# A 512-step recurrence on one core: x loaded through GpSimd's queue, rows of 1 KB, another prologue

## The chip, the core and the metric

The kernel runs on one core of a Trainium2 chip. A core has TensorE (PE, matrix products, with its weight loads listed apart as PEld), VectorE (DVE), ScalarE (ACT), GpSimd (POOL) and SyncE (SP). They run side by side and meet at semaphores. The metric is device microseconds of one launch; less is better.

## The reference: what is computed

The input x has 4 batches of 512 tokens of 256 features, cond is 4 x 256. Two layers, each with a residual:

```python
ys  = cond / sqrt(256)
d   = rsqrt((ys*ys) @ (w0*w0) + 1e-8)
x2  = x + ((x * ys) @ w0) * d            # per batch
xp  = x2 @ Wx + b                        # 4 x 512 x 256
h   = cond
for t in range(512):                     # strictly one after another
    h = tanh(xp[:, t] + h @ Wh)
    out[:, t] = x2[:, t] + h
```

All is in float32. The 512 steps depend on each other: a step is a product of the 4 x 256 state with a 256 x 256 matrix and a tanh.

## The kernel before, in words

Features lie on partitions, so the state of one step is two halves of 128 partitions by 4 columns (one per batch), in `h_t`. The 512 tokens are cut into 32 blocks of L = 16. One turn of a loop, `turn` (L297 on PE, L410 on DVE, L448 on ACT), does the 16 steps of one block, here called s = 0 to 15. Each engine has its own loop with its own register.

A step on PE is `recurrence` (L284): sixteen small products (two halves of the input k, two of the output, four column tiles of 32), each recorded twice because float32 takes two passes, so 32 records. They add h @ Wh to `z_all` in PSUM, into which `seed` (L367, DVE) has put xp + b of the whole block before, once for the even steps and once for the odd ones. ACT then does two tanh (L453), one for each half, and PE may go on. Even and odd steps take the four quarters in another order, so that ACT's first half starts while PE does the second.

While ACT works, PE has a gap, and into the gap of each step goes one piece of other work, chosen by s (L304 to L328): at s = 0 the transposition of the next block's x rows (`transpose_x`, L216), at s = 5 and 6 the product with w0, at s = 7 the transposition of finished output rows (`transpose_out`, L219), at s = 9 and 10 the product with Wx, and at all others a product of zeros with 512 columns that nobody reads (`stream_zeros(FILL)`, L211). DVE does the elementwise work of the neighbouring blocks (scaling, adding, copying out of PSUM).

SP loads and stores the blocks. A block of x or of the output is 64 tokens by 256 features. It lies in `x_rows` and `out_rows` as 128 partitions (two feature halves) by 128 columns, so it is moved by two DMAs of 64 rows of 512 bytes, and one transposition on PE turns it all. SP's loop computes its DRAM addresses in registers; its last turns are written out. The thresholds of the waits are computed from the loop's register: `i * L + s + 1` for the state (L290), `2 * i + 1 + s` for the seed (L301).

Before the loop stands a prologue: load the weights (w0 and Wx from ACT, Wh from POOL), transpose cond, square w0, sum the energy, take its inverse square root on POOL (L204), and bring the first block through both layers with whole-array products (L233). PE fills its waits there with zeros products as well.

Of the kernel before, what the change touches and what calls it, by code (L numbers as in the profile page):

```python
# [7 lines left out]
ALU = mybir.AluOpType  # L8
ACT = mybir.ActivationFunctionType

P = 128
# [7 lines left out]

L = 16  # L20

WINDOW = 1
# [9 lines left out]


def build_cond_residual_rnn(nc, x, cond, w0, wx, wh, bias, out):
# [3 lines left out]
    HL = L // 2  # L38
    N = B * L
    PAD = (WINDOW - 1) * B  # L40
    SLOT = WINDOW * B
    SLOTS = L // 2
    assert HALVES == 2 and D == HALVES * P and T == BLOCKS * L and L % 4 == 0 and BLOCKS >= 4
    assert HALVES * N == P and SLOTS * SLOT <= BANK
    assert X_TRANSPOSE < LINEAR[0] and LINEAR[-1] < OUT_TRANSPOSE < HL < INPUT[0] and INPUT[-1] < L - 2

    ctx = ExitStack()
    with ctx:
# [26 lines left out]
        x_rows = sb("x_rows", [P, 2, P])  # L75
# [5 lines left out]
        h_t = sb("h_t", [P, HALVES, PAD + L * B])  # L81
        sum_t = sb("sum_t", [P, HALVES, B, L])
        out_rows = sb("out_rows", [P, P])
# [7 lines left out]
        xt_ps, out_ps = rows_ps[:, 0:P], rows_ps[:, P:2 * P]  # L91
# [13 lines left out]
        x_loaded = sem("x_loaded")  # L105
        zeros_set = sem("zeros_set")
        h_cleared = sem("h_cleared")
# [12 lines left out]
        z_opened = sem("z_opened")  # L120

        z_ready = [sem("z0_ready"), sem("z1_ready")]
        h_ready = [sem("h0_ready"), sem("h1_ready")]
        z_seeded = sem("z_seeded")
        x_transposed = sem("x_transposed")
        x_t_ready = sem("x_t_ready")
        xs_ready = sem("xs_ready")
        lin_summed = sem("lin_summed")
        lin_ready = sem("lin_ready")
        x2_ready = sem("x2_ready")  # L130
        x2_kept = sem("x2_kept")
        input_summed = sem("input_summed")
        sum_ready = sem("sum_ready")
# [11 lines left out]
        def token_rows(dram, t0, half):  # L145
            return dram[:, bass.ds(t0, L), half * P:(half + 1) * P]
# [7 lines left out]
        def _(sp):  # L154
            def load_rows(slot, t0, loaded):
                for half in range(HALVES):
                    sp.dma_start(x_rows[half * N:(half + 1) * N, slot, :], token_rows(x, t0, half)).then_inc(loaded, DMA)  # L157

            def store_rows(t0):
                for half in range(HALVES):  # L160
                    sp.dma_start(token_rows(out, t0, half), out_rows[half * N:(half + 1) * N, :]).then_inc(out_stored, DMA)
# [4 lines left out]
            load_rows(0, L, x_loaded)  # L166

            def load(i):
# [313 lines left out]
```

## Time and profile before

| what | value |
|---|---|
| median of 3 runs | 378.52 us (378.06 to 379.08) |
| the profiled execution's own time | 376.24 us |
| its span (first to last instruction) | 374.1 us |
| PE busy | 358.5 us, 96% |
| ACT busy | 157.1 us, 42% |
| DVE busy | 90.5 us, 24% |
| POOL busy | 3.7 us, 1% |
| DMA | 5.14 MB, 14 GB/s on the mean |

The busy share of PE says little: the zeros products fill its gaps. What counts is the time from one tanh to the next. In the timeline a row with "x32" merges 32 instructions; the bracket at its end says how long the engine had been idle before, and what released it.

### The profile page before, as it was taken

The numbers are of one execution on the slowest core, as the hardware profiler recorded it, in microseconds if no ns is written. First come the engines' busy times: TensorE is split into PE (matmuls) and PEld (weight loads), VectorE is DVE, ScalarE is ACT, GpSimd is POOL, SyncE is SP. The second block draws the span as 40 slices with busy tenths as digits, with TensorE's granted clock in tenths as the row PEclk, the third lists the DMA queues.
The fourth block names the chain that finished last, engine by engine and source line by source line (L and its number), as shares of the span: only waits on it lengthen the run. The fifth ranks groups of instructions, "written<-read, shape, count | busy, mean of one in ns | idle before, by whom it ended". The sixth has DMA issues, their size and how long they took to land.

```text
span 374.1 us, 41613 instructions
## 1 busy us (share of the span) xinstructions
PE 358.5 (96%) x18895; PEld 241.1 (64%) x18895; DVE 90.5 (24%) x433; ACT 157.1 (42%) x1026; POOL 3.7 (1%) x13
## 2 busy tenths in 40 slices
PE   6979999999999999999999999999999999999995
PEld 3667666666666666666666666666666666666663
DVE  2212122122212212221221222122122212212221
ACT  1223444444444444444444444444444444444442
POOL 3000000000000000000000000000000000000000
PEclk9999999999999999999999999999999999999999
DMA  3000000000000000000000000000000000000000
GB/s 99 11 4 9 14 12 9 14 14 11 11 14 12 9 14 14 11 11 14 12 10 14 14 11 11 14 11 11 14 14 10 11 14 11 11 14 14 10 4 14
DMA packets 9749, 5.14 MB, mean 14 GB/s; under 512 B 844, under 2 KB 9680, under 8 KB 9744
## 3 DMA queue, kind: packets, MB, share of 16 engines
q1 hardware_dynamic: 9120, 4.27, 4.0%
q10 hardware_dynamic: 544, 0.52, 0.4%
q0 software_dynamic: 80, 0.26, 0.2%
q8 instruction: 5, 0.08, 0.1%
HBM read 2.95 MB, written 2.10 MB: 14 GB/s over the span
## 4 chain that ended last, share of the span: by engine, by line
PE 95%; issue 2%; DMA 1%; SPq 0%; DVE 0%; ACT 0%; DVEq 0%
PE z_all L224 60%; PE idle_ps L211 19%; PE lin_ps L224 5%; PE input_ps L224 4%; PE rows_ps L216 2%; PE rows_ps L219 2%; DMA x_rows<-in_x_dram 1%; PE input_ps L233 1%; PE lin_ps L233 1%; SPq L157 0%; ACT h_t L453 0%; SPq L163 0%; DVE sum_t L364 0%; DVE out_rows L377 0%; DVE z_all L373 0%
## 5 line engine op out<-in xcount | busy, mean ns | idle before, releaser
L224 PEld LDWEIGHTS z_all<-h_t,wh_sb 128*32 128x32 f32 x16384 | 200.8, 112 | 120.1 <-ACT h_t L453 102.4
L224 PE MATMUL z_all<-h_t,wh_sb 128*32 128x4 f32 x16384 | 246.8, 178 | 8.0 <-issue 2.3
L453 ACT ACTIVATE h_t<-z_all 128x4 f32<-128x4 f32 x1024 | 155.6, 174 | 210.8 <-PE z_all L224 209.7
L211 PE MATMUL idle_ps<-zeros 128*32 128x512 bf16 x331 | 128.4, 392 | 0.0
L373 DVE TENSOR_TENSOR z_all<-input_ps,bias_t 128x64 f32<-128x64 f32 x66 | 15.3, 233 | 143.3 <-ACT h_t L453 140.9
L352 DVE TENSOR_TENSOR lin_t<-lin_ps,demod 128x128 f32<-128x128 f32 x33 | 9.6, 292 | 117.2 <-PE lin_ps L224 115.3
L211 PEld LDWEIGHTS idle_ps<-zeros 128*32 128x32 bf16 x331 | 33.4, 102 | 1.1 <-issue 0.8
L224 PE MATMUL lin_ps<-xs_t,w_sb 128*32 128x64 f32 x1024 | 27.5, 226 | 0.0
L224 PE MATMUL input_ps<-x_next,wx_sb 128*32 128x64 f32 x1024 | 26.8, 223 | 0.0
L364 DVE TENSOR_TENSOR sum_t<-x_now,h_t 128x32 f32<-128x32 f32 x130 | 21.6, 207 | 5.1 <-issue 5.1
L224 PEld LDWEIGHTS lin_ps<-xs_t,w_sb 128*32 128x32 f32 x1024 | 18.8, 112 | 0.0
L224 PEld LDWEIGHTS input_ps<-x_next,wx_sb 128*32 128x32 f32 x1024 | 18.2, 113 | 0.0
L359 DVE COPY x_now<-x_next 128x64 f32<-128x64 f32 x65 | 12.7, 195 | 4.5
L216 PE MATMUL rows_ps<-ident,x_rows 128*128 128x128 f32 x33 | 11.3, 342 | 2.2 <-DMA x_rows<-in_x_dram 2.2
L219 PE MATMUL rows_ps<-ident,sum_t 128*128 128x128 f32 x33 | 11.0, 333 | 0.7 <-DVE sum_t L364 0.7
L377 DVE COPY out_rows<-rows_ps 128x128 f32<-128x128 f32 x33 | 9.6, 292 | 3.0 <-PE rows_ps L219 1.4
L347 DVE TENSOR_TENSOR xs_t<-rows_ps,ys 128x128 f32<-128x128 f32 x33 | 9.4, 284 | 3.5 <-PE rows_ps L216 3.5
L356 DVE TENSOR_TENSOR x_next<-lin_t,x_t 128x128 f32<-128x128 f32 x33 | 9.6, 292 | 1.1
L348 DVE COPY x_t<-rows_ps 128x128 f32<-128x128 f32 x33 | 9.3, 281 | 0.0
L216 PEld LDWEIGHTS rows_ps<-ident,x_rows 128*128 128x128 f32 x33 | 4.7, 142 | 3.6 <-DMA x_rows<-in_x_dram 3.0
L219 PEld LDWEIGHTS rows_ps<-ident,sum_t 128*128 128x128 f32 x33 | 4.6, 140 | 1.6 <-DVE sum_t L364 1.0
L233 PEld LDWEIGHTS input_ps<-x_next,wx_sb 128*128 128x128 f32 x8 | 1.8, 328 | 0.8 <-issue 0.8
(30 smaller groups left out, 15.4 us busy)
## 6 DMA issues: line engine op xcount, KB each, us to landing
x_rows<-in_x_dram SPq DMA_DIRECT2D x66, 32.0 KB
out_dram<-out_rows SPq DMA_DIRECT2D x64, 32.0 KB
w_sb<-in_L_cond_weight_dram ACTq DMA_DIRECT2D x1, 256.0 KB, 2.8
wx_sb<-in_L_cond_Wx_dram ACTq DMA_DIRECT2D x1, 256.0 KB, 3.1
wh_sb<-in_L_cond_Wh_dram POOLq DMA_DIRECT2D x1, 256.0 KB, 4.4
cond_rows<-in_cond_dram SPq DMA_DIRECT2D x1, 4.0 KB
bias_t<-in_L_cond_b_dram SPq DMA_DIRECT2D x1, 1.0 KB, 4.0
```

Source lines behind the costliest of these rows:

```text
L211: nc.tensor.matmul(idle_ps[0:Q, 0:n], zeros[:, 0:Q], zeros[:, 0:n], start=True, stop=True, tile_position=(0, 0))
L216: nc.tensor.transpose(xt_ps, x_rows[:, slot, :], ident[:]).then_inc(x_transposed, 1)
L219: nc.tensor.transpose(out_ps, sum_t[:].rearrange("p h b t -> p (h b t)"), ident[:]).then_inc(out_transposed, 1)
L224: last = nc.tensor.matmul(dst[Q * q:Q * (q + 1), :], weights[:, at:at + Q], moving, tile_position=(0, Q * q), **flags)
L347: nc.vector.tensor_tensor(cut(xs_t, 0, L), rows(xt_ps), per_column(ys), ALU.mult).then_inc(xs_ready, 1)
L352: nc.vector.tensor_tensor(cut(lin_t, 0, L), rows(lin_ps[:, 0:HALVES * N]), per_column(demod), ALU.mult)\
L356: nc.vector.tensor_tensor(x2_next[:], lin_t[:], x_t[:], ALU.add).then_inc(x2_ready, 1)
L359: nc.vector.tensor_copy(cut(x2_now, lo, hi), cut(x2_next, lo, hi)).then_inc(x2_kept, 1)
L364: last = nc.vector.tensor_tensor(sum_t[:, half, :, lo:hi], x2_now[:, half, :, lo:hi], h, ALU.add)
L373: nc.vector.tensor_tensor(dst, src, every, ALU.add).then_inc(z_seeded, 1)
L377: nc.vector.tensor_copy(out_rows[:], out_ps).then_inc(out_rows_ready, 1)
L453: nc.scalar.activation(h_t[:, half, h_at:h_at + B], z_columns(s % 2, half, z_at, z_at + B), ACT.Tanh).then_inc(h_ready[half], 1)
```

## The change

What it does:

- Loop registers. PE's loop now counts `turn` = 1, 17, 33, ..., and the semaphores count in steps of L, so that a wait's threshold is the register itself or the register plus a constant. The two fused multiply-adds that computed `i * L` are gone, and seeds of even and odd steps have a semaphore each.
- Rows of 1 KB. `x_rows` and `out_rows` are 64 partitions by 256 columns. A block is one DMA of 64 rows of 1 KB, but two transpositions on PE, and a zeros product of 128 columns stands ahead of each pair. Each DVE copy out is 64 x 256.
- Queues. The loop's loads of x are issued by POOL, written out 32 times, each after step 2 of a turn (`LOAD_AT`). SP issues only the stores, written out 32 times, each after step 10 (`STORE_AT`). The load of Wh moves from POOL to ACT.
- Prologue. The first x is one DMA; Wx is loaded after ACT's table load; the squares of w0 are split between DVE and ACT; Wx is applied to x and to the scaled first layer apart, added up in PSUM, all in 32-column tiles; several zeros products are shorter or gone.

```diff
-        def turns(engine, turn):
-            with nc.Fori(0, BLOCKS, engines=(engine.engine,)) as i:
-                turn(i)
+        def turns(engine, first, step):
+            return nc.Fori(first, first + BLOCKS * step, step, engines=(engine.engine,))
...
-            load_rows(1, 0, x_first_loaded)
+            sp.dma_start(x_rows[:, 1, :], token_rows(x, 0)).then_inc(x_first_loaded, DMA)
...
-            load(0)
-            with sp.Fori(1, BLOCKS - 2) as i:
-                load(i)
-                store(i - 1)
...
+            for i in range(BLOCKS):
                 sp.wait_ge(out_rows_ready, i + 2)
+                if i < BLOCKS - 1:
+                    sp.wait_ge(z_ready[0], (i + 1) * L + STORE_AT + 1)
+                sp.dma_start(token_rows(out, i * L), out_rows[:]).then_inc(out_stored, DMA)
...
+            for n in range(1, BLOCKS + 1):
+                if n > 1:
+                    pool.wait_ge(x_transposed, n)
+                    pool.wait_ge(z_ready[0], (n - 2) * L + LOAD_AT + 1)
+                pool.dma_start(x_rows[:, 0, :], token_rows(x, min(n, BLOCKS - 1) * L)).then_inc(x_loaded, DMA)
...
             def transpose_x(slot):
-                nc.tensor.transpose(xt_ps, x_rows[:, slot, :], ident[:]).then_inc(x_transposed, 1)
+                for half in range(HALVES):
+                    last = nc.tensor.transpose(xt_ps[:, half * N:(half + 1) * N],
+                                               x_rows[:, slot, half * P:(half + 1) * P], ident[0:N, 0:N])
+                last.then_inc(x_transposed, 1)
 
             def transpose_out():
-                nc.tensor.transpose(out_ps, sum_t[:].rearrange("p h b t -> p (h b t)"), ident[:]).then_inc(out_transposed, 1)
+                for half in range(HALVES):
+                    last = nc.tensor.transpose(out_ps[:, half * P:(half + 1) * P],
+                                               sum_t[:, half].rearrange("p b t -> p (b t)"), ident[:])
+                last.then_inc(out_transposed, 1)
...
-                        pe.wait_ge(h_ready[k], i * L + s + 1)
+                        pe.wait_ge(h_ready[k], turn + s if s else turn)
...
+            by_tiles(input_ps[:, 0:HALVES * N], zeros, 0, zeros[:, 0:HALVES * N], start=True, stop=True)
             for half, k in PIECES:
-                last = whole_array_piece(input_ps, wx_sb, x2_next, half, k)
+                piece_of_product(input_ps, wx_sb, x_t, half, k, start=False, stop=True, skip_group_check=True)
+            stream_zeros(256)
+            for k in range(HALVES):
+                pe.wait_ge(lin_first_ready, k + 1)
+                for half in range(HALVES):
+                    last = piece_of_product(input_ps, wx_sb, lin_t, half, k, start=False, stop=True,
+                                            skip_group_check=True)
...
                     if s == X_TRANSPOSE:
-                        pe.wait_ge(x_loaded, HALVES * DMA * (i + 1))
+                        pe.wait_ge(x_loaded, turn + (DMA - 1))
+                        stream_zeros(HALVES * N)
                         transpose_x(0)
...
                     elif s == OUT_TRANSPOSE:
-                        pe.wait_ge(sum_ready, 2 * i + 1)
+                        pe.wait_ge(sum_ready, turn + (HL - 1))
+                        stream_zeros(HALVES * N)
                         transpose_out()
```

The start of PE's loop before: the branch into the loop, then step 0 and its gap. "ISA" at L142 and L290 are the fused multiply-adds; `z_all` rows are the recurrence, `rows_ps` the transposition of x.

```order
L142 UNCONDITIONAL_BRANCH
L142 ISA
L290 ISA [waits z_seeded]
L224 MATMUL z_all<-h_t,wh_sb 32x4 [waits h0_ready]
L224 MATMUL z_all<-h_t,wh_sb 32x4 x7
L224 MATMUL z_all<-h_t,wh_sb 32x4 [waits h1_ready]
L224 MATMUL z_all<-h_t,wh_sb 32x4 x7
L305 ISA
L216 MATMUL rows_ps<-ident,x_rows 128x128 [waits x_loaded]
L301 REGISTER_ALU
L290 REGISTER_ALU [waits z_seeded]
```

The same place of PE's program in the changed kernel.

```order
L291 UNCONDITIONAL_BRANCH [waits out_cleared,wh_loaded]
L216 MATMUL z_all<-h_t,wh_sb 32x4 [waits h0_ready,z_even_seeded]
L216 MATMUL z_all<-h_t,wh_sb 32x4 x7
L216 MATMUL z_all<-h_t,wh_sb 32x4 [waits h1_ready]
L216 MATMUL z_all<-h_t,wh_sb 32x4 x7
L299 REGISTER_ALU
L197 MATMUL idle_ps<-zeros 32x128 [waits x_loaded]
L203 MATMUL rows_ps<-ident,x_rows 128x64 x2
```

Nothing stands between the branch and the recurrence now; in the gap behind it one transposition has become a zeros product and two.

SP's program before: its loads and stores, the part from the second UNCONDITIONAL_BRANCH on being its loop.

```order
L163 DMA cond_rows<-in_cond_dram 4x256
L157 DMA x_rows<-in_x_dram 64x1x128 x2
L165 DMA bias_t<-in_L_cond_b_dram 128x2x1
L157 DMA x_rows<-in_x_dram 64x1x128 x4
L177 UNCONDITIONAL_BRANCH
L177 ISA
L157 ISA
L157 DMA x_rows<-in_x_dram 64x1x128
L157 ISA
L157 DMA x_rows<-in_x_dram 64x1x128
L173 REGISTER_ALU
L161 ISA
```

The end of POOL's program in the changed kernel, where these loads stand now.

```order
L176 MEMSET h_t 128x2x28
L177 MEMSET x_now 128x8x8
L178 MEMSET sum_t 128x8x8
L179 MEMSET out_rows 1x1
L183 TENSOR_TENSOR demod<-energy,minus_half 128x8 [waits energy_ready,minus_half_set]
L190 DMA x_rows<-in_x_dram 64x1x256
L190 DMA x_rows<-in_x_dram 64x1x256 [waits z0_ready,x_transposed] x31
```

The loads have no address arithmetic any more, and the one for the loop's first turn stands behind the inverse square root.

## Rows read from the trace of the kernel before

**Rows 1.** The page: chain that ended last, by engine and line.
```profile
PE z_all L224 60%; PE idle_ps L211 19%; PE lin_ps L224 5%; PE input_ps L224 4%; PE rows_ps L216 2%; PE rows_ps L219 2%; DMA x_rows<-in_x_dram 1%; PE input_ps L233 1%; PE lin_ps L233 1%; SPq L157 0%; ACT h_t L453 0%; SPq L163 0%; DVE sum_t L364 0%; DVE out_rows L377 0%; DVE z_all L373 0%
```

**Rows 2.** Timeline around a turn's start: start, duration (us), engine, line, instruction.
```profile
105.58 0.33 ACT L453 ACTIVATE h_t<-z_all 128x4 f32<-128x4 f32 x2 [0.36 <-PE z_all L224]
105.81 0.38 PEld L224 LDWEIGHTS z_all<-h_t,wh_sb 128*32 128x32 f32 x32 [0.25 <-ACT h_t L453]
...
106.81 0.38 PE L211 MATMUL idle_ps<-zeros 128*32 128x512 bf16 x1
106.91 0.33 ACT L453 ACTIVATE h_t<-z_all 128x4 f32<-128x4 f32 x2 [0.36 <-PE z_all L224]
107.29 0.51 PEld L224 LDWEIGHTS z_all<-h_t,wh_sb 128*32 128x32 f32 x32 [0.41 <-ACT h_t L453]
...
107.87 0.27 ACT L453 ACTIVATE h_t<-z_all 128x4 f32<-128x4 f32 x2 [0.63 <-PE z_all L224]
```

**Rows 3.** Queue instructions of L142 and L290: duration in ns, min/median/max.
```profile
L142 PEldq FUSED_REGOPS  x32: 50/50/50, 10.5 to 358.4; - x32
L142 PEldq COMPARE_BRANCH  x32: 76/208/234, 29.2 to 369.2; - x32
L290 PEldq FUSED_REGOPS  x32: 37/37/42, 13.0 to 358.5; - x32
```

**Rows 4.** Timeline, steps 2 and 3 of two neighbouring turns, tanh starts.
```profile
98.17 0.38 ACT L453 ACTIVATE h_t<-z_all 128x4 f32<-128x4 f32 x2 [0.36 <-PE z_all L224]
98.92 0.33 ACT L453 ACTIVATE h_t<-z_all 128x4 f32<-128x4 f32 x2 [0.36 <-PE z_all L224]
...
109.20 0.33 ACT L453 ACTIVATE h_t<-z_all 128x4 f32<-128x4 f32 x2 [0.36 <-PE z_all L224]
109.89 0.33 ACT L453 ACTIVATE h_t<-z_all 128x4 f32<-128x4 f32 x2 [0.36 <-PE z_all L224]
```

**Rows 5.** The same steps in turn 30, where SP's program is written out.
```profile
348.63 1.24 SPq L157 DMA_DIRECT2D x_rows<-in_x_dram  x2
349.65 0.27 ACT L453 ACTIVATE h_t<-z_all 128x4 f32<-128x4 f32 x2 [0.36 <-PE z_all L224]
350.28 0.33 ACT L453 ACTIVATE h_t<-z_all 128x4 f32<-128x4 f32 x2 [0.36 <-PE z_all L224]
```

**Rows 6.** Timeline, the gap of step 7 with its transposition.
```profile
101.56 0.14 PEld L219 LDWEIGHTS rows_ps<-ident,sum_t 128*128 128x128 f32 x1
101.57 0.33 ACT L453 ACTIVATE h_t<-z_all 128x4 f32<-128x4 f32 x2 [0.36 <-PE z_all L224]
101.82 0.36 PEld L224 LDWEIGHTS z_all<-h_t,wh_sb 128*32 128x32 f32 x32
```

**Rows 7.** Timeline, the prologue and the first turn.
```profile
2.48 0.37 PE L252 MATMUL lin_ps<-ident,cond_rows 4*128 4x4 f32 x2
...
3.60 0.69 DVE L393 TENSOR_TENSOR w_sq<-w_sb 128x512 f32<-128x512 f32 x1 [0.21 <-DMA w_sb<-in_L_cond_weight_dram]
6.38 0.18 PEld L216 LDWEIGHTS rows_ps<-ident,x_rows 128*128 128x128 f32 x1 [3.05 <-DMA x_rows<-in_x_dram]
...
7.79 1.68 POOL L204 TENSOR_TENSOR demod<-energy,minus_half 128x8 f32<-128x8 f32 x1 [4.84 <-DVE energy L396]
...
13.05 0.80 PEld L224 LDWEIGHTS z_all<-h_t,wh_sb 128*32 128x32 f32 x32 [0.40 <-issue]
...
17.97 0.44 PEld L224 LDWEIGHTS lin_ps<-xs_t,w_sb 128*32 128x32 f32 x16
...
23.85 0.40 PE L224 MATMUL z_all<-h_t,wh_sb 128*32 128x4 f32 x16 [0.83 <-issue]
...
29.37 0.59 PE L211 MATMUL idle_ps<-zeros 128*32 128x512 bf16 x1
```

**Rows 8.** The page: loads of Wx and Wh, with us from issue to landing.
```profile
wx_sb<-in_L_cond_Wx_dram ACTq DMA_DIRECT2D x1, 256.0 KB, 3.1
wh_sb<-in_L_cond_Wh_dram POOLq DMA_DIRECT2D x1, 256.0 KB, 4.4
```

More of the change, by code:

```diff
@@ L31 @@
 INPUT = (9, 10)
+LOAD_AT = 2
+STORE_AT = 10
 def build_cond_residual_rnn(nc, x, cond, w0, wx, wh, bias, out):
@@ L72, in build_cond_residual_rnn @@
         tanh_probe = sb("tanh_probe", [1, 1])
-        x_rows = sb("x_rows", [P, 2, P])
+        x_rows = sb("x_rows", [N, 2, D])
+        out_rows = sb("out_rows", [N, D])
         x_t = sb("x_t", [P, HALVES, B, L])
@@ L241, in _ @@
                 for parity in range(2):
-                    for q in range(QUADS):
-                        last = nc.tensor.matmul(z_columns(parity, half, 0, SLOTS * SLOT)[Q * q:Q * (q + 1), :],
-                                                zeros[:, 0:Q], zeros[:, 0:SLOTS * SLOT], start=True, stop=True,
-                                                tile_position=(0, Q * q))
+                    last = by_tiles(z_columns(parity, half, 0, SLOTS * B), zeros, 0, zeros[:, 0:SLOTS * B],
+                                    start=True, stop=True)
             last.then_inc(z_opened, 1)
-            stream_zeros(1280)
+            stream_zeros(1024)
             pe.wait_ge(ident_ready, 1)
@@ L328, in turn @@
                         stream_zeros(FILL)
-            turns(pe, turn)
-            pe.wait_ge(sum_ready, 2 * BLOCKS + 1)
+            pe.wait_ge(sum_ready, HL * (2 * BLOCKS + 1))
             transpose_out()
@@ L397, in _ @@
                                     ALU.add).then_inc(energy_ready, 1)
+            dve.wait_ge(lin_summed, 1)
             dve.wait_ge(demod_ready, 1)
-            make_x2(1)
-            dve.wait_ge(x2_ready, 1)
-            keep_x2(0, HL)
-            dve.wait_ge(z_opened, 1)
-            dve.wait_ge(input_summed, 1)
-            dve.wait_ge(bias_loaded, DMA)
-            dve.wait_ge(out_cleared, 2)
-            seed(0)
-            seed(1)
-            def turn(i):
+            for half in range(HALVES):
+                factor = demod[:, half].rearrange("p (b o) -> p b o", o=1).broadcast_to([P, B, L])
+                nc.vector.tensor_tensor(lin_t[:, half], rows(lin_ps[:, half * N:(half + 1) * N]), factor, ALU.mult)\
+                    .then_inc(lin_first_ready, 1)
+            dve.wait_ge(z_opened, 1)
+            dve.wait_ge(bias_loaded, DMA)
+            dve.wait_ge(input_summed, 1)
+            for parity in range(2):
+                seed(parity, 1)
+            dve.wait_ge(lin_first_ready, HALVES)
+            dve.wait_ge(x_t_ready, L)
+            nc.vector.tensor_tensor(x2_next[:], lin_t[:], x_t[:], ALU.add).then_inc(x2_ready, L)
+            dve.wait_ge(x2_ready, L)
+            dve.wait_ge(out_cleared, 3)
+            keep_x2(0, HL)
+            with turns(dve, 0, 1) as i:
                 dve.wait_ge(x2_kept, 2 * i + 1)
                 add_out(HL, L)
-                dve.wait_ge(sum_ready, 2 * i + 1)
+                dve.wait_ge(sum_ready, HL * (2 * i + 1))
                 keep_x2(HL, L)
```

164 lines of the change are left out of this document (70 added, 94 removed).

## The prediction

> **What bounds the kernel now.** I read the chain of waits first. It lies almost wholly on PE [rows 1], but the busy share misleads, since the zeros products are filling. The timeline shows the real bound: tanh, restart of PE, recurrence, tanh. In a plain step PE's weight loads start 0.23 us after ACT's start (105.58 to 105.81), and two plain steps take 105.58 to 106.91, 1.33 us, so 0.665 us a step [rows 2]. 512 of those are 340.5 us. The span is 374.1, so some 33 us are something else, and only those can move: the program of a plain step is not changed. They are the prologue (the loop's first weight load is at 13.05 [rows 7]), a first turn and a half that are slow, a step at each turn's start that is too long, and small excesses inside a turn.
>
> I then read the exceptions one by one. Step 0: ACT goes from 106.91 to 107.87, 0.96 instead of 0.63 to 0.70. PE restarts 0.38 after ACT, not 0.23, and its loads take 0.51, not 0.38 [rows 2]. Between lie the branch (208 ns) and two fused register instructions of 50 and 37 ns [rows 3]. Step 3: 0.75 (98.17 to 98.92) or 0.69 (109.20 to 109.89) in turns in which SP's loop computes addresses for its loads [rows 4]; in turn 30, where SP's program is written out but the load stands at the same place, it is 0.63 [rows 5]. The transpositions cost nothing today, but just so: at step 7 the weight load of the transposition stands at 101.56, the next recurrence starts at 101.82 with no idle time ahead of it, 0.25 after ACT's start [rows 6]. So one transposition fills a gap of 0.26 us to the brim.
>
> **The change part by part.** Durations are those of the profiled execution (376.24 us, span 374.1); differences are added to the median, 378.52. The profile ran 2.3 us faster than that median, which I take as a shift that both kernels share.
>
> *Loop registers.* Two fused instructions go from the path at step 0: 50 + 37 = 0.087 us [rows 3], times 32 turns, 2.8 us gained. Bounds: nothing, if the restart waits for the branch's fetch alone, and the whole lateness, 0.38 - 0.23 = 0.15, times 32 = 4.8. I take 2.8, the instructions' own time. The compare-and-branch stays, and so do the register additions of the other steps. DVE has more additions now, but idles for three quarters of the time.
>
> *SP's loop written out.* Step 3's excess is 0.12 in one turn and 0.06 in the next, mean 0.09, against turn 30. There are 29 turns with SP's loop: 0.09 x 29 = 2.6 us gained. Bounds 0 (static issue or POOL's issue does the same harm) and 2.6. I take 2.6, since turn 30 has the load without the excess.
>
> *Two transpositions for one, and 128 columns of zeros.* The nearest row for a pair is cond's in the prologue: two in 0.37 us on PE, where a single record there lasts about 0.25, so the second adds some 0.12 us at the lower of the two clock levels [rows 7], thus about 0.06 at the upper one with 4 moving columns. The price of columns comes from the zeros product: 512 columns last 0.59 us at 29.37 and 0.38 at 106.81 [rows 2, 7], 0.21 apart, as halving the clock would make it, so 128 columns cost about 0.05 at the upper level and 64 about 0.03. A second transposition adds 0.09 to 0.11, the zeros 0.05, and the first is smaller than today's by 0.03 to 0.05: about 0.10 per gap. The gap is full [rows 6], and the recurrence behind it has no slack, so the excess goes on the chain: two gaps a turn, 0.19 us, times 32 = 6.1 us lost. Bounds: 0, if the pair and the zeros overlap fully with what fills the gap today; and a second transposition as long as the first, 0.26 + 0.05 = 0.31 per gap, 19.8 us. I take 6.1, near cond's row.
>
> *Prologue.* Today x arrives at 6.38, long after w0 at 3.60 [rows 7], because it shares the DMA engines with 768 KB of weights. In the changed kernel Wx is issued behind ACT's table load, at about 3.2, and Wh later still. x then has only w0 beside it, and I take it at 3.6, with w0. From there: transposition 0.4, DVE's two passes and the energy to 5.0, inverse square root 1.68 plus hand-over 0.3 [rows 7] to 6.9. Wx lands at 3.2 + 3.1 = 6.3 (7.6 by Wh's 4.4) [rows 8]. A product in tiles is 0.44 per eight [rows 7], so x @ Wx is 0.9 with its zeroing 0.2: 7.4; zeros 0.2, the second product 0.9: 8.5; seeds 0.6: 9.1 to 9.6 for the first recurrence, against 13.05. I take 3.5 us gained, bounds 1.5 (late Wx, and x no earlier than 4.8) and 4.5. Wh, issued at about 4.2, is there at 4.2 + 4.4 = 8.6. POOL's load for the first turn stands behind the inverse square root; at 6.9 + 4.4 it could land at 11.3 [rows 8], needed at about 10.5. It is a quarter of Wh's size with nothing beside it, so I count 0, at worst 0.8.
>
> *First turn.* PE stops with "issue" three times in it; the one at 23.85 is 0.83 us [rows 7]. The changed prologue has 93 products on PE where there were 54, so a stop may come earlier or one may be added: half of one, 0.4 us lost, bounds 0 and 0.8. At 29.37 the zeros product still lasts 0.59 us: PE works at its lower level (1.2 GHz) there, although the profile's clock row reads full speed, and the steps of this stretch are longer for it. That the end of this stretch moves with the loop's start is assumed in the 3.5 us.
>
> The Trainium skill bears on this ("Runtime: NRT & Kernel Launch", Instruction fetch mechanics): instructions come in blocks of 16 KiB, 256 of them, fetched in sequence. By that rule a longer prologue adds a block boundary, a whole stop rather than half: 0.4 us more. The trace agrees in that the stops occur once, in the first turn, and not in later turns.
>
> *Tail.* One store DMA for two saves an issue of about half SP's 1.24 us pair [rows 5], 0.6; a second transposition and a copy of 256 columns return about 0.3. Gained 0.3, bounds 0 and 0.6.
>
> Sum: - 2.8 - 2.6 + 6.1 - 3.5 + 0.4 - 0.3 = - 2.7 us, thus 375.8.
>
> **Queues and the new waits.** POOL's load waits for step 2 and the transposition. What is queued behind it is only the next load, and the time until it is needed is 13 steps, 8.7 us, against 4.4 from issue to landing for four times the bytes. SP's store waits for step 10, and `out_rows` is next written at step 7 of the following turn, again 13 steps. Neither should be seen.
>
> **The rivals.**
>
> (A) The pairs are hidden: the two transpositions are pipelined well enough for the gap. For it: a tile product's records overlap. Against: no idle time is left at 101.82 [rows 6]. Then 375.8 - 6.1 = 369.7.
>
> (B) Slower: the transposition pairs at steps 0 and 7. If the second runs wholly after the first, each gap runs over by 0.31; at half the way to it, 0.20 a gap, the loss is 12.8 us instead of 6.1, and the time 382.5; in full it is 389.5. The sign turns at 6.1 + 2.7 = 8.8 us, 0.14 us a gap. For it: the gap is full today. Against: cond's pair at 0.12 at the lower level.
>
> (C) The change doesn't do what it says at step 3: the issue of a DMA disturbs whichever queue makes it, and step 3 or 10 stays long. Then 375.8 + 2.6 = 378.4. For it: the excess stands beside DMA issues; against it turn 30.
>
> (D) POOL's loads come late, held up by DVE's copies from SBUF to SBUF or by their own software. To be seen it must eat 8.7 us; a late load then stops PE at step 0 each turn. If each is late by 0.3 us, that is 9.6 us: 385.4. DVE's next such copy is some steps after step 2.
>
> The Trainium skill states such a rule ("SBUF — State Buffer", the "DVE blocks DMA" trap): while VectorE copies float32 from SBUF to SBUF, GpSimd cannot write descriptors, and the DMA starves. By that rule this change is for the worse; no row here shows it, since the one load through POOL ran before DVE had such a copy.
>
> (E) The clock's upper level comes a turn earlier, as the prologue's products stand closer together: 16 steps at about 0.17 us less, 2.7 us, thus 373.1.
>
> **How the numbers follow.** Forecast 0.42 (its own range 372.5 to 379), A 0.20, B 0.18, C 0.14, D 0.03, E 0.03. What can be told from no change is about 1.1 us either way. Faster: most of the forecast (0.36), A, E: 0.59. Within: 0.05 of the forecast and two thirds of C: 0.15. Slower: B, D, the rest of C and a bit of the forecast: 0.26. The range runs from below A (a hidden pair and more gained at step 0) to B at half way: 368.5 to 383.
>
> **What would show it.** In the changed profile the first recurrence should start between 9 and 10; ACT from step 15 to 0 should be shorter by about 0.09; step 3 should be 0.63 in every turn; the intervals behind the two transposition gaps should be longer by 0.1 each; and no "DMA x_rows" wait should stand ahead of step 0's gap. I am wrong if the transposition gaps cost nothing or more than 0.14 each, if x stops PE in any turn, or if the plain step is no longer 0.665.

## The result and the profile after

The changed kernel takes 373.34 us (373.01 to 373.58, 4 runs) against 378.29 (377.67 to 379.08) for the kernel before: ratio 0.9867, 95% interval 0.9846 to 0.9888, 4.95 us less. Forecast was 375.8, 2.7 us less. The direction is right; the gain is 1.8 times the forecast, and the time lies 0.8 us above the lower end of the range for the likeliest case (372.5 to 379). Of some versions below, single executions are 1.4 to 24% slower than the rest; the ratios leave them out.

The page of the changed kernel shows, shortened: busy time and instructions of each engine, the clock row (tenths of full speed in 40 slices of 9.3 us), one queue (packets, MB), and the first lines of its chain.

```profile
PE 355.6 (96%) x19103; PEld 239.8 (65%) x19103; DVE 96.5 (26%) x434; ACT 155.4 (42%) x1027; POOL 22.4 (6%) x44
...
PEclk9755799999999999999999999999999999999998
...
q8 instruction: 6, 0.10, 0.1%
...
PE z_all L216 58%; PE idle_ps L197 20%; PE lin_ps L216 5%; PE input_ps L216 5%; PE rows_ps L209 3%; PE rows_ps L203 3%; DMA x_rows<-in_x_dram 2%; POOL demod L183 0%; ACT h_t L456 0%; DVE out_rows L372 0%; SPq L155 0%; DVE sum_t L359 0%; DVE xs_t L342 0%; DVE x_t L343 0%; DVE energy L391 0%
```

The chain looks as in [rows 1]; the gain can't be read there. Its profiled execution took 373.24 us, its span is 371.4. Three stretches tell where the time went.

First the prologue and the first step, from the timeline (start, duration, engine, line, instruction, in brackets the idle time ahead of it and what ended it).

```profile
1.27 0.42 ACTq L446 DMA_DIRECT2D wx_sb<-in_L_cond_Wx_dram  x1
...
4.84 0.28 PEld L203 LDWEIGHTS rows_ps<-ident,x_rows 64*128 64x128 f32 x2 [2.11 <-DMA x_rows<-in_x_dram]
...
6.24 1.67 POOL L183 TENSOR_TENSOR demod<-energy,minus_half 128x8 f32<-128x8 f32 x1 [4.48 <-DVE energy L391]
...
7.87 0.81 POOL L190 DMA_DIRECT2D x_rows<-in_x_dram  x1
...
9.82 0.58 PE L216 MATMUL z_all<-h_t,wh_sb 128*32 128x4 f32 x32 [0.26 <-DVE z_all L368]
...
10.40 0.27 ACT L456 ACTIVATE h_t<-z_all 128x4 f32<-128x4 f32 x2 [6.52 <-PE z_all L216]
...
11.00 0.23 PE L197 MATMUL idle_ps<-zeros 128*32 128x128 bf16 x1 [0.59 <-DMA x_rows<-in_x_dram]
```

The first recurrence starts at 9.82 instead of 13.05 [rows 7], the first tanh at 10.40. Then PE stands 0.59 us, since the loop's first x went out on POOL only at 7.87, behind the inverse square root. The forecast counted nothing for this, at worst 0.8 us.

Second the first two turns. These are PE's stops with "issue" (it waited for nothing that the profile shows), and the granted clock by stretch (busy time and count of each engine, then the clock as a share of full speed, DMA share, GB/s).

```profile
15.13 0.39 PE L216 MATMUL z_all<-h_t,wh_sb 128*32 128x4 f32 x12 [0.59 <-issue]
...
18.96 0.43 PE L216 MATMUL z_all<-h_t,wh_sb 128*32 128x4 f32 x17 [0.72 <-issue]
...
22.47 0.43 PE L216 MATMUL z_all<-h_t,wh_sb 128*32 128x4 f32 x19 [0.81 <-issue]
...
26.45 0.53 PE L216 MATMUL z_all<-h_t,wh_sb 128*32 128x4 f32 x25 [0.61 <-issue]
```

```profile
10.00:13.50 3.50, 2.89 (x150) 1.86 (x146) 1.30 (x7) 1.20 (x8) 0.47 (x1) 1.00 0.05 15
13.50:41.00 27.50, 24.77 (x1050) 19.45 (x1044) 4.58 (x20) 8.62 (x56) 0.76 (x2) 0.50 0.04 10
41.00:60.00 19.00, 18.76 (x1053) 12.74 (x1052) 5.56 (x25) 8.37 (x57) 1.22 (x2) 1.00 0.04 10
```

Four stops instead of three, at steps 6, 8, 11 and 15 of the first turn, and PE at half its clock (1.2 GHz) from 13.5 to 41 us, where in the profiled execution of before it left that level at 35. Both differ from execution to execution, as the other traces will show.

Third the steady turns. Two tanh rows, the last ones ahead of turns 3 and 31, give the turn; the rest is the start of a turn (step 15 to step 0) and the gap of step 7.

```profile
51.58 0.33 ACT L456 ACTIVATE h_t<-z_all 128x4 f32<-128x4 f32 x2 [0.36 <-PE z_all L216]
...
355.65 0.33 ACT L456 ACTIVATE h_t<-z_all 128x4 f32<-128x4 f32 x2 [0.36 <-PE z_all L216]
```

```profile
105.85 0.33 ACT L456 ACTIVATE h_t<-z_all 128x4 f32<-128x4 f32 x2 [0.36 <-PE z_all L216]
106.17 0.36 PEld L216 LDWEIGHTS z_all<-h_t,wh_sb 128*32 128x32 f32 x30 [0.35 <-DVE z_all L368]
...
106.64 0.27 ACT L456 ACTIVATE h_t<-z_all 128x4 f32<-128x4 f32 x2 [0.45 <-PE z_all L216]
106.86 0.38 PEld L216 LDWEIGHTS z_all<-h_t,wh_sb 128*32 128x32 f32 x32
```

```profile
100.41 0.33 ACT L456 ACTIVATE h_t<-z_all 128x4 f32<-128x4 f32 x2 [0.36 <-PE z_all L216]
100.45 0.14 PEld L209 LDWEIGHTS rows_ps<-ident,sum_t 128*64 128x64 f32 x2
100.79 0.35 PEld L216 LDWEIGHTS z_all<-h_t,wh_sb 128*32 128x32 f32 x32 [0.20 <-ACT h_t L456]
101.23 0.27 ACT L456 ACTIVATE h_t<-z_all 128x4 f32<-128x4 f32 x2 [0.50 <-PE z_all L216]
```

The turn is (355.65 - 51.58) / 28 = 10.860 us. Before, the same 28 turns ran from 52.33 to 358.25, 10.926. Step 0's interval is 0.79 here (105.85 to 106.64). The 0.96 of [rows 2] was the longer of two values: in the trace of before, this interval goes 0.80, 0.96, 0.80, 0.96 from turn to turn, 0.87 on the mean. Step 3's is 0.63 in every turn. Behind step 0's gap, with its two transpositions, PE restarts 0.22 after ACT, as in a plain step: nothing was lost there. Behind step 7's, it restarts 0.38 after ACT, and that interval is 0.82 instead of 0.70.

Averaged over turns 3 to 29, from all tanh rows, in us:

| interval | before | after |
|---|---|---|
| into step 0 | 0.87 | 0.80 |
| into step 3 | 0.73 | 0.63 |
| step 7 to step 8 | 0.70 | 0.83 |
| into step 10 | 0.74 | 0.70 |
| all others | 0.63 or 0.70 | the same |

### The profile page after: what moved, and what is told of

It is laid out like the page before. It is cut to its first block, busy times and chain, and to the rows that moved or that the text cites. A ratio compares the mean times of both kernels' runs of the same rounds, so it can differ in the third digit from the quotient of the medians.

```text
span 371.4 us, 41741 instructions
## 1 busy us (share of the span) xinstructions
PE 355.6 (96%) x19103; PEld 239.8 (65%) x19103; DVE 96.5 (26%) x434; ACT 155.4 (42%) x1027; POOL 22.4 (6%) x44
## 4 chain that ended last, share of the span: by engine, by line
PE 94%; issue 2%; DMA 2%; POOL 0%; DVE 0%; ACT 0%; SPq 0%; DVEq 0%; POOLq 0%
PE z_all L216 58%; PE idle_ps L197 20%; PE lin_ps L216 5%; PE input_ps L216 5%; PE rows_ps L209 3%; PE rows_ps L203 3%; DMA x_rows<-in_x_dram 2%; POOL demod L183 0%; ACT h_t L456 0%; DVE out_rows L372 0%; SPq L155 0%; DVE sum_t L359 0%; DVE xs_t L342 0%; DVE x_t L343 0%; DVE energy L391 0%
## 5 line engine op out<-in xcount | busy, mean ns | idle before, releaser
L216 PEld LDWEIGHTS z_all<-h_t,wh_sb 128*32 128x32 f32 x16384 | 198.5, 113 | 117.2 <-ACT h_t L456 88.4
L216 PE MATMUL z_all<-h_t,wh_sb 128*32 128x4 f32 x16384 | 242.3, 178 | 8.0 <-issue 2.7
L197 PE MATMUL idle_ps<-zeros 128*32 128x512 bf16 (+1 forms) x389 | 140.3, 361 | 0.6 <-DMA x_rows<-in_x_dram 0.6
L197 PEld LDWEIGHTS idle_ps<-zeros 128*32 128x32 bf16 x389 | 39.5, 102 | 0.7 <-DMA x_rows<-in_x_dram 0.7
L190 POOL DMA_DIRECT2D x_rows<-in_x_dram x32 | 19.7, 617 | 320.4 <-PE z_all L216 320.4
L209 PE MATMUL rows_ps<-ident,sum_t 128*64 128x128 f32 x66 | 13.9, 294 | 0.8 <-DVE sum_t L359 0.8
L372 DVE COPY out_rows<-rows_ps 64x256 f32<-64x256 f32 x33 | 13.8, 417 | 1.9 <-PE rows_ps L209 1.0
L203 PE MATMUL rows_ps<-ident,x_rows 64*128 64x64 f32 x66 | 11.3, 253 | 1.6 <-DMA x_rows<-in_x_dram 1.6
L203 PEld LDWEIGHTS rows_ps<-ident,x_rows 64*128 64x128 f32 x66 | 6.7, 141 | 3.7 <-DMA x_rows<-in_x_dram 2.1
L209 PEld LDWEIGHTS rows_ps<-ident,sum_t 128*64 128x64 f32 x66 | 4.7, 112 | 3.5 <-DVE sum_t L359 1.1
```

The lines of the kernel that those rows point to most:

```text
L190: pool.dma_start(x_rows[:, 0, :], token_rows(x, min(n, BLOCKS - 1) * L)).then_inc(x_loaded, DMA)
L197: nc.tensor.matmul(idle_ps[0:Q, 0:n], zeros[:, 0:Q], zeros[:, 0:n], start=True, stop=True, tile_position=(0, 0))
L203: last = nc.tensor.transpose(xt_ps[:, half * N:(half + 1) * N], x_rows[:, slot, half * P:(half + 1) * P], ident[0:N, 0:N])
L209: last = nc.tensor.transpose(out_ps[:, half * P:(half + 1) * P], sum_t[:, half].rearrange("p b t -> p (b t)"), ident[:])
L216: last = nc.tensor.matmul(dst[Q * q:Q * (q + 1), :], weights[:, at:at + Q], moving, tile_position=(0, Q * q), **flags)
L372: nc.vector.tensor_copy(out_rows[:], out_ps).then_inc(out_rows_ready, 1)
```

## The experiments

Each kernel ran with 11 or 17 executions of the kernel before on the same chip. Ratios are to those. The longer program, the fused instruction put back and the two versions with the output transpositions in two gaps ran on another chip than the rest; there the kernel before took 377.45 us (375.71 to 380.53).

**The kernel before again.** No edit.

> The kernel before, unchanged. Its profiled execution took 376.2 us and had PE at the lower clock level until 35 us, its timed runs 377.7 to 379.1. Theory 1 (the level moves the time): this execution's span is within 0.5 us of its time less 2.1, and its lower stretch ends a different number of steps late; with a time near 378.3 the zeros products should last 0.59 us until about 45 to 50 us, since the 2.1 us missing are 12 to 13 steps at 0.17 us. Rival (the gap is a shift between profiled and timed executions of every kernel): the lower stretch ends at 35 us again and the profiled execution is again 2 us faster than the timed ones.

Measured: 378.11 us, ratio 1.0001 (0.9978 to 1.0023); single executions from 376.96 to 380.09. The profiled one took 377.80, span 375.6. Two zeros products of it, before and after the change of level:

```profile
39.96 0.59 PE L211 MATMUL idle_ps<-zeros 128*32 128x512 bf16 x1
...
40.77 0.38 PE L211 MATMUL idle_ps<-zeros 128*32 128x512 bf16 x1
```

The last tanh ahead of turn 3:

```profile
53.74 0.33 ACT L453 ACTIVATE h_t<-z_all 128x4 f32<-128x4 f32 x2 [0.36 <-PE z_all L224]
```

The level rose at about 40.5, not 35, which theory 1 had at 45 to 50: right in direction, too far in size, since some of the difference lies in longer stops. Ahead of turn 3 this execution is 1.41 us behind the one of the forecast (53.74 against 52.33); after that both turns are equal (10.93). So 1.4 of the 1.56 us between the two profiled executions arose before turn 3. The rival, a shift between profiled and timed executions of every kernel, falls: this profiled execution lies in the middle of the timed ones, and so does the changed kernel's (373.24 in 373.01 to 373.58).

**SP's loop written out, in the kernel before.**

```diff
-            with sp.Fori(1, BLOCKS - 2) as i:
+            for i in range(1, BLOCKS - 2):
                 load(i)
                 store(i - 1)
```

> The kernel before with SP's loop of 29 turns written out, all addresses constant, nothing else. Theory 1 (address arithmetic and DMAs with register addresses on SP disturb PE's steps 3 and 10): both excesses, 0.09 and 0.04 us a turn, go, in all 0.13 x 29 = 3.8 us less, and step 10 is 0.70. Rival (they come from where the DMA stands, or from two DMAs a block): no more than 0.5 us changes.

Measured: 373.82 us, ratio 0.9896 (0.9871 to 0.9920). This one edit alone brings 4.2 us by the medians (377.99 to 373.82; 3.9 by the ratio), with the same transfers at the same places. The tanh rows of steps 2 and 3 and SP's loads:

```profile
108.00 1.17 SPq L157 DMA_DIRECT2D x_rows<-in_x_dram  x2
...
109.01 0.27 ACT L453 ACTIVATE h_t<-z_all 128x4 f32<-128x4 f32 x2 [0.36 <-PE z_all L224]
...
109.64 0.33 ACT L453 ACTIVATE h_t<-z_all 128x4 f32<-128x4 f32 x2 [0.36 <-PE z_all L224]
```

Step 3 is 0.63, step 10 is 0.70, the turn 10.817. Theory 1 holds: steps 3 and 10 lose their 0.13 us a turn, 3.8 us over 29 turns. Step 0 gives 0.015 back (0.89 in every turn, where it was 0.80 and 0.96 in turn), so that the turn gains 0.11, 3.2 us; the rest is within the spread of the first turns. Whether the register addresses or the loop's own instructions on SP do the harm was not tried apart.

**The loads of x on SP, in the changed kernel.**

```diff
-                pool.dma_start(x_rows[:, 0, :], token_rows(x, min(n, BLOCKS - 1) * L)).then_inc(x_loaded, DMA)
+                sp.dma_start(x_rows[:, 0, :], token_rows(x, min(n, BLOCKS - 1) * L)).then_inc(x_loaded, DMA)
```

(with its two waits, each ahead of the store of the block three earlier; the first two loads ahead of all stores)

> The changed kernel with the loop's loads of x on SP instead of POOL, same places, constant addresses. Theory 1 (in the loop the queue makes no difference, only the first load does, since on POOL it stands behind the inverse square root): PE's wait of 0.6 us in step 0 of the first turn goes, the turns after keep their 10.86 us, in all 0.6 us less or nothing, if the fetch stops take its place. Rival (POOL's software queue costs or spares time in each turn): a turn changes by 0.05 us or more, 1.6 us in all.

Measured: 372.74 us, ratio 0.9864 (0.9839 to 0.9888), within 0.0003 of the changed kernel's. The turn is 10.862. PE's wait for x in the first turn is gone, but the stops of the first turn stand nearly where they stood:

```profile
13.74 0.29 PE L221 MATMUL z_all<-h_t,wh_sb 128*32 128x4 f32 x12 [0.44 <-issue]
...
17.66 0.32 PE L221 MATMUL z_all<-h_t,wh_sb 128*32 128x4 f32 x17 [1.66 <-issue]
...
21.46 0.43 PE L221 MATMUL z_all<-h_t,wh_sb 128*32 128x4 f32 x19 [1.39 <-issue]
...
25.16 0.54 PE L221 MATMUL z_all<-h_t,wh_sb 128*32 128x4 f32 x25 [0.33 <-issue]
```

They stand before the same instructions (12, 17, 19, 25 left of the step's records) and 3.7 to 3.9 us apart, as they do in the changed kernel (3.5 to 4.0). Here PE ran at its full clock up to 19 us, came to each stop sooner and stood longer (1.66 and 1.39 against 0.72 and 0.81). So a faster PE gains little in the first turn: its pace there is that of something that comes every 3.5 to 4 us. The trace shows a candidate: the queue that the page calls "instruction" (q8) moves packets of 16 KB, here at 11.35, 15.12, 18.86 and 22.68, and each stop ends 2.4 to 2.6 us after one of them starts. In the traces of the changed kernel, of before and of its repetition it is 2.2 to 3.0 us. So the stops are most likely waits for the program's own text; this is a reading of times, no run was made to test it. The queue of x makes no difference to the time: theory 1.

**A longer program ahead of the loop, in the changed kernel.**

```diff
-            stream_zeros(512)
+            for _ in range(40):
+                stream_zeros(8)
             pe.wait_ge(x_first_loaded, DMA)
```

> The changed kernel with 40 zeros products of 8 columns in the prologue in place of one of 512, thus 39 more pairs of weight load and matmul ahead of the loop, where PE waits for x anyway. Theory 1 (the stops of the first turn stand at fixed distances in PE's program, 256 instructions apart): all stops of the first turn come about 78 instructions, a bit more than one step, earlier; their number, four, stays or becomes five, and each costs 0.6 to 0.8 us on PE. The first recurrence still starts near 9.8 us. Rival (the stops belong to steps, or to DMA traffic): they stay at the same steps.

Measured: 372.81 us, ratio 0.9868 (0.9825 to 0.9912). The stops:

```profile
17.91 0.44 PE L216 MATMUL z_all<-h_t,wh_sb 128*32 128x4 f32 x19 [0.81 <-issue]
...
21.42 0.32 PE L216 MATMUL z_all<-h_t,wh_sb 128*32 128x4 f32 x9 [0.33 <-issue]
...
25.00 0.55 PE L216 MATMUL z_all<-h_t,wh_sb 128*32 128x4 f32 x28 [0.34 <-issue]
```

They fall into steps 7, 10 and 14 instead of 8, 11 and 15, one step earlier each, as theory 1 has it. There are three, not four or five, and two of them are shorter than the 0.6 to 0.8 expected. The stops belong to places in PE's program; a place need not make a stop. The expectation called the distance 256 instructions; the runs show only that the places move with the program's length, and that a loop that has run once has no stops any more. From first to last tanh the first turn took 15.78 us here, with PE at its lower level all the time, and 15.52 in the run before, with PE at full clock up to 19 us: one more sign that PE's speed doesn't set its pace.

The medians show no cost of the 39 pairs. But one step of the steady turn changed, though nothing in the loop did. Step 15, step 0 and step 1 of a turn:

```profile
103.70 0.33 ACT L457 ACTIVATE h_t<-z_all 128x4 f32<-128x4 f32 x2 [0.36 <-PE z_all L216]
104.48 0.27 ACT L457 ACTIVATE h_t<-z_all 128x4 f32<-128x4 f32 x2 [0.46 <-PE z_all L216]
105.17 0.33 ACT L457 ACTIVATE h_t<-z_all 128x4 f32<-128x4 f32 x2 [0.42 <-PE z_all L216]
```

The interval into step 1, behind step 0's pair of transpositions, is 0.69 on the mean instead of 0.63, and 0.67 to 0.72 in every turn from turn 3 on; the turn is 10.90 instead of 10.86. Why is open. It means that a difference of 0.06 us in one step can come from something ahead of the loop, such as where the loop stands in PE's program, and need not come from an edit inside it.

**32 columns of zeros ahead of the transpositions, in the changed kernel.**

```diff
-                        stream_zeros(HALVES * N)
+                        stream_zeros(Q)
```

(at steps 0 and 7)

> The changed kernel with 32 instead of 128 columns of zeros ahead of each pair of transpositions. Theory 1 (step 7's gap runs over because its work is longer than the gap): 96 columns are 0.04 us at the upper level, so the 0.13 us of excess per turn falls to about 0.09, in all 1.3 us less, while step 0 stays as it is. Rival 1 (the excess is a fixed price of two transpositions in a row): nothing changes. Rival 2 (the zeros hold the clock at its upper level): a stretch at the lower level appears or grows, each step in it 0.17 us more.

Measured: 372.23 us, ratio 0.9843 (0.9816 to 0.9869), 1.1 us below the changed kernel, though the intervals overlap. Step 7 to step 8 is 0.79 on the mean instead of 0.83; in this row pair it is 100.37 to 101.16:

```profile
100.37 0.33 ACT L456 ACTIVATE h_t<-z_all 128x4 f32<-128x4 f32 x2 [0.37 <-PE z_all L216]
100.38 0.14 PEld L209 LDWEIGHTS rows_ps<-ident,sum_t 128*64 128x64 f32 x2
100.72 0.35 PEld L216 LDWEIGHTS z_all<-h_t,wh_sb 128*32 128x32 f32 x32 [0.20 <-ACT h_t L456]
101.16 0.27 ACT L456 ACTIVATE h_t<-z_all 128x4 f32<-128x4 f32 x2 [0.46 <-PE z_all L216]
```

The expected 0.04 came: the excess follows the length of what stands in the gap (theory 1).

**The output transpositions in two gaps, in the changed kernel.**

```diff
                     elif s == OUT_TRANSPOSE:
                         pe.wait_ge(sum_ready, turn + (HL - 1))
                         stream_zeros(HALVES * N)
-                        transpose_out()
+                        transpose_out([0])
+                    elif s == OUT_TRANSPOSE + 1:
+                        stream_zeros(HALVES * N)
+                        transpose_out([1])
```

(`transpose_out` takes the halves that it is to do)

> The changed kernel with the two output transpositions in two gaps, steps 7 and 8, each behind 128 columns of zeros. Theory 1 (the 0.13 us of excess after step 7 is the second transposition in one gap): the interval is 0.70 again, and step 8's too, 0.13 x 32 = 4.2 us less in all, about 369.2. Rival (any output transposition behind zeros costs about 0.07): half of it stays at each step, nothing changes in sum.

Measured: 368.24 us, ratio 0.9744 (0.9692 to 0.9797). The ratio is of four executions, 367.09 to 368.27; the other two took 373.19 and 378.23, the latter no less than the kernel before. Steps 7 and 8:

```profile
108.05 0.33 ACT L460 ACTIVATE h_t<-z_all 128x4 f32<-128x4 f32 x2 [0.36 <-PE z_all L217]
108.09 0.11 PEld L209 LDWEIGHTS rows_ps<-ident,sum_t 128*64 128x64 f32 x1
108.32 0.35 PEld L217 LDWEIGHTS z_all<-h_t,wh_sb 128*32 128x32 f32 x32
...
108.77 0.27 ACT L460 ACTIVATE h_t<-z_all 128x4 f32<-128x4 f32 x2 [0.39 <-PE z_all L217]
```

The interval is 0.72, the next one, behind step 8's gap, a plain 0.63, the turn 10.739, 0.12 less than the changed kernel's. So the second transposition in one gap cost 0.11 (0.83 to 0.72), and 0.02 of the excess stay. Over 32 turns the turn's difference is 3.9 us. This version is 9.2 us below the kernel before on its chip by the medians, and its ratio is the lowest of all. It is also the first of which executions fall behind: in step 8's gap 128 columns of zeros and a transposition stand where 512 columns of zeros stood.

**Both: two gaps, and x on SP.** The two edits together.

> As the one with the transpositions in two gaps, and with the loop's loads of x on SP. Theory 1 (POOL costs only the wait of 0.6 us in the first turn, and even that is taken back by the fetch stops): within 0.6 us of the one before it. Rival (the queue matters once the loop is tighter): more than 1 us apart. Either way near 369 if the transpositions' excess goes.

Measured: 370.95 us median, ratio 0.9793 (0.9724 to 0.9862). The profiled execution took 367.69, and its turn is 10.731 (10.739 in the version before it). The medians of all six are 2.7 us apart, but each takes in two executions that fell behind (374.96 and 382.00 here). The other four are 367.69, 367.70, 368.96 and 372.94, middle 368.3, against 367.9 for the version before. So the turns are alike, as theory 1 has it, and the runs tell no difference in time. Whether x on SP makes this version less steady stays open.

**One fused instruction back ahead of step 0, in the changed kernel.**

```diff
-            with turns(pe, 1, L) as turn:
+            with turns(pe, 0, 1) as i:
+                turn = i * L + 1
```

> The changed kernel with PE's loop counting 0, 1, 2, ... again and turn = i * L + 1 computed by one fused instruction ahead of step 0 (the kernel before had two there). Theory 1 (register instructions between the branch and step 0 lie on the path at their own length): the interval from step 15's tanh to step 0's grows from 0.80 by 0.04 to 0.05 us, in all 1.3 to 1.6 us more. Rival (the restart after the branch waits for something else): nothing changes.

Measured: 372.87 us, ratio 0.9878 (0.9837 to 0.9918); the interval into step 0 is 0.81, not 0.84 to 0.85. Theory 1 falls. The queue rows of the changed kernel show that the experiment was weaker than meant:

```profile
L291 PEldq MOVE  x33: 29/29/35, 8.6 to 355.8; - x33
L291 PEldq COMPARE_BRANCH  x32: 76/208/229, 26.7 to 366.4; - x32
L284 PEldq EVENT_SEMAPHORE  x32: 51/51/51, 8.8 to 355.9; - x32
```

Where two fused instructions stood (50 and 37 ns), the changed kernel has a move (29) and a wait of its own (51) for the second of two semaphores: 80 ns for 87. The experiment only swapped the move for a fused instruction of 44 ns, 15 ns more, of which at most 0.01 us shows. The program's order shows neither move nor wait as instructions, so "nothing stands between the branch and the recurrence" was wrong.

**The loop-register thresholds alone, in the kernel before.**

```diff
-                        pe.wait_ge(h_ready[k], i * L + s + 1)
+                        pe.wait_ge(h_ready[k], turn + s if s else turn)
...
-            turns(pe, turn)
+            with nc.Fori(1, 1 + BLOCKS * L, L, engines=(pe.engine,)) as turn:
```

(with the semaphores counting in steps of 16, and two for the seeds)

> The kernel before with the loop-register thresholds alone (PE's loop counts 1, 17, 33, ..., semaphores count in steps of 16, seeds have two semaphores). The interval into step 0 is 0.87 to 0.89 us in the kernel before and 0.80 in the changed one. Theory 1 (the thresholds make that difference, by what they spare around the branch): it falls to 0.80, 0.08 x 32 = 2.5 us less. Rival (a register instruction more or less did nothing in the changed kernel, so the difference comes from another part, such as what stands in step 0's gap or the prologue): it stays at 0.87, and the time stays within 0.5 us of the kernel before.

Measured: 378.01 us, ratio 1.0004 (0.9986 to 1.0022). Into step 0: 0.87, as before, but now in every turn. Step 3 has even become 0.77 (0.73), and the turn is 10.97. The rival holds in this kernel.

**Thresholds and SP's program together, in the kernel before.** Both edits.

> The kernel before with the loop-register thresholds and with SP's program written out. Theory (the two parts add up): 0.08 + 0.13 us a turn less than before, in all 6.5 us, about 371.2, and a turn of 10.72 to 10.74 us, below the changed kernel's 10.86 by the 0.13 that the second output transposition costs there. Rival (thresholds do nothing): as SP's program alone, 373.8, with a turn of 10.82.

Measured: 373.45 us, ratio 0.9849 (0.9823 to 0.9874). Step 15 and step 0 of a turn:

```profile
108.56 0.33 ACT L452 ACTIVATE h_t<-z_all 128x4 f32<-128x4 f32 x2 [0.37 <-PE z_all L224]
109.36 0.27 ACT L452 ACTIVATE h_t<-z_all 128x4 f32<-128x4 f32 x2 [0.47 <-PE z_all L224]
```

On the mean it is 0.82 into step 0 instead of the 0.89 of SP's program alone, and the turn is 10.759, 0.06 less. So in this trace the turn gains by the thresholds once SP's loop is gone; with SP's loop running the saving shows nowhere. In the times it is not clear: expected were 6.5 us in all and 371.2, measured are 4.8 by the medians and 5.7 by the ratio, and against SP's program alone it is 0.4 by the medians and 1.8 by the ratios, whose intervals touch. What makes the 0.07 was not found. The instructions ahead of step 0 are the changed kernel's, a move and a wait of its own, 80 ns for 87; and the run with the longer program moved one step by 0.06 with no edit in the loop. How SP's loop takes it back was not found either.

**Two gaps and 32 columns of zeros, in the changed kernel.** Both edits, at steps 0, 7 and 8.

> The changed kernel with the output transpositions in two gaps, and 32 instead of 128 columns of zeros ahead of all transpositions. Theory (a gap's excess is what its work is longer than the gap): the 0.02 us left at step 7 goes too, 0.7 us less than with 128 columns, about 367.5. Rival (less work in the gaps brings the lower clock level back in places): a later end of the first lower stretch, or a second one, and no gain.

Measured: three of seven executions took 366.54 to 370.32 (ratio of these 0.9761, 0.9729 to 0.9793), the other four 396 to 458; the profiled one is of these four. Its zeros products where the level changes:

```profile
164.27 0.59 PE L197 MATMUL idle_ps<-zeros 128*32 128x512 bf16 x1
...
165.67 0.38 PE L197 MATMUL idle_ps<-zeros 128*32 128x512 bf16 x1
```

PE works at 1.2 GHz up to 165 us. Of the 17 executions of the kernel before and the 12 and 5 of the other two kernels that ran beside it none did that. Nor did any of the six with 32 columns of zeros but both transpositions in one gap, while two of six fell behind in each version with two gaps and 128 columns. The three versions that do this share step 8's gap without its 512 columns. This speaks for the rival (less work in the gaps leaves PE at the lower level). But only executions that fell behind show it, and no run put the 512 columns back, so it is not shown, and the expected 0.7 us can't be read.

## Why the direction was right and the size was not

The step that failed is the sum over the steady turns, and in it mostly the price of two transpositions for one. For registers, SP's loop and transpositions the forecast had - 2.8 - 2.6 + 6.1 = + 0.7 us. The traces have - 2.4 (step 0) - 2.7 (step 3) - 1.1 (step 10) + 4.2 (step 7) = - 2.0 us. These 2.7 us are more than the 2.2 us by which the gain was forecast too small. Now term by term, in the order of the sum.

**Loop registers, 2.8 gained.** The interval into step 0 fell from 0.87 to 0.80, by 0.075 x 32 = 2.4 us, near enough, but not for the reason given. The 87 ns of instructions were replaced by 80 others, putting 15 ns back did next to nothing, and the same thresholds gain nothing beside SP's loop. What shortens the interval stays open.

**SP's loop written out, 2.6 gained.** This term was too small, and what it measured lies outside its bounds of 0 and 2.6. Steps 3 and 10 are worth 3.8 us, and the edit alone 4.2 by the medians (1.04%, 0.80 to 1.29%). I counted step 3 and left out step 10, which my own reading of turn 30 would have shown: 0.04 x 29 = 1.1 us. Rival C, that the issue of a DMA disturbs PE whatever makes it, is out: step 3 is 0.63 with the same two DMAs on SP, with one on SP, and with one on POOL.

**Two transpositions for one, 6.1 lost.** 0.13 x 32 = 4.2 us lost, all of it at step 7: the largest error of the sum, 1.9 us. Step 0's pair, priced at 3.0 us, costs nothing in the changed kernel; step 7's costs 0.13 a turn where 0.095 stood. Step 0's pair moves 64 columns each, step 7's 128 columns each; that this is the difference was not tried apart, and with the longer program ahead, step 0's pair did cost 0.06. That step 7's gap was full, and that an excess goes straight on the chain, is shown by two experiments (96 columns of zeros fewer: 0.04; two gaps: 0.11). I had put one price on both gaps, and a low one: its own parts, 0.09 to 0.11 and 0.05 less 0.03 to 0.05, make 0.09 to 0.13.

**Prologue, 3.5 gained.** 13.92 to 10.40 for the first tanh: 3.5, and 3.2 for the first recurrence (13.05 to 9.82). The way was another, so part of the hit is luck. Wx was issued at 1.27, not 3.2: ACT's queue issued it while the table load ran (1.21 to 2.49). x came at 4.84, not 3.6, and with it the inverse square root ended at 7.91, not 6.9. In the sum Wx's late arrival had held up the last products; in the trace it holds up nothing, and the late x does. The two nearly cancelled.

**First turns, 0.4 lost.** From the first tanh to the last one ahead of turn 3, before took 38.4 us in the execution of the forecast and 39.8 in its repetition, the changed kernel 41.2. That looks like a loss of 1.4 to 2.8. It isn't one that the runs show: this stretch differs as much between executions. Over the five profiles of the kernel before and its versions it is 38.3 to 40.6, mean 39.1; over seven of the changed kernel and its versions (all but the one with the profile of 396 us) 38.4 to 41.7, mean 39.7. The lower level ended at 35 to 44 us in the former and at 32 to 41 in the latter. The changed kernel and its versions have two to four stops, 1.3 to 3.8 us in sum, against three, 2.2 to 3.3 us in sum. So 0.6 lost is the best guess, and 0.4 is neither borne out nor refuted. By the rule of the Trainium skill, "Runtime: NRT & Kernel Launch" (Instruction fetch mechanics), a longer program crosses one block boundary more, and the term would have been 0.8 instead of 0.4. The trace agrees on the added packet: six on q8, and on the page of before

```profile
q8 instruction: 5, 0.08, 0.1%
```

It agrees on the added stop too in the changed kernel's own profile, but not in all its versions; which of the two guesses was better can't be told.

**Tail, 0.3 gained.** Inside the span nothing: from the last tanh to the end it is 4.8 us before and 4.9 after. Outside it 0.3: time less span is 2.1 before, 1.8 after, and so it is in the versions of both. The term's size came out by another way than the one given: luck.

**The base.** I took the 2.3 us between profiled execution and median as a shift of both kernels. It wasn't: the profiled execution of before was an early riser (level up at 35), its repetition at 40.5 took 377.80. Profile to profile the kernels are 3.0 us apart (376.24 to 373.24), close to the forecast's 2.7; median to median 4.95. That the 3.0 looks like a hit is luck: the 2.7 us of the turns are hidden there by the early riser and by the changed kernel's slow first turns.

In sum: prologue - 3.5, turns - 2.0, outside the span - 0.3, first turns + 0.6 on the mean of the profiles: - 5.2, against the measured - 4.95.

**The rivals and signs.** A (pairs hidden) holds for step 0 and not for step 7. B, C and D are out, D wholly: with POOL's loads the turn is 10.860, with SP's 10.862. The trap that the Trainium skill describes in "SBUF — State Buffer" doesn't show in these runs: POOL's 32 DMAs land 3.0 us after issue on the median, and have over 8 us. E (the upper level a turn earlier) is out: full clock was granted in the prologue, at about 10 us, but lost at 13.5, and the level came back 21 to 30.5 us after the first tanh, against 21 to 30 in the versions of before. Two of the signs of being wrong came true: one of the two gaps costs nothing, and x stopped PE in the first turn, 0.59 us. The plain step stayed as it was.

## What to carry to other kernels

Look at what idle queues do, not only at engines: no engine waited for the address arithmetic of SP's loop, and writing that loop out was worth about 4 us, more than the prologue's 3.5. Price each gap by itself: of two pairs of transpositions one was free and the other ran over by 0.13 us. Where a gap in a latency-bound loop is filled to the brim, an added piece goes on the chain by what it runs over, so try cutting it over two gaps before counting it as lost; that was worth 3.9 us of turns here, though two of six executions then fell behind. And before an estimate is added to a median, or two profiles are subtracted, see how much the profiled executions of one kernel differ by themselves: here 1.4 us ahead of turn 3.

## What the runs showed of the hardware

- SP's loop, with its addresses computed in registers, lengthens two steps of PE's chain by 0.10 and 0.04 us a turn while it runs. Writing it out is shown to be the cure; the way in which it acts, and which of its instructions does, is not.
- PE's first pass through its loop is paced: stops at fixed places in the program, 3.5 to 4.1 us apart, and none in later passes. With PE at full clock up to 19 us two of them were 1.66 and 1.39 us long instead of 0.72 and 0.81. Each ends 2.2 to 3.0 us after a 16 KB packet on the instruction queue starts, in the four traces read for it; after 42 us that queue moves nothing more.
- ACT's queue issued a DMA at 1.27 us, while ACT's table load ran from 1.21 to 2.49.
- The clock row can read full speed where PE works at half: in the kernel before it reads 9 throughout, while zeros products of 512 columns last 0.59 us up to 35 or 40.5 and 0.38 after. The duration of a known product is the surer clock.
